# A graph block kernel: the first 70 of 196 edge groups as a dense weight matrix

## The diff under test

The matrix W is made dense for the first 70 groups (`NA`), whose targets lie in the first tiles, and both sums multiply it by `h` on TensorE. For the first 35 groups the targets must lie in tiles 0 and 1, for the next 35 in tiles 1 to 6 (`STREAMS`). For each of the two streams there is a table in HBM, `pair_dram`, whose rows are 128 floats: a row for each pair of a source node and a target tile.

- In `scattered_sum`, beside the first 150 groups, half as many "side" groups are prepared (72, `KG`): VectorE makes keys of (source, target tile), compares them within each quarter, and makes one-hot matrices; TensorE multiplies them; ScalarE copies the product and the goal indices into a record of 258 KB and writes it to HBM. SP also loads key lists and zeroes the two tables (80 DMAs of 320 KB). VectorE counts edges outside the allowed tiles; if there are any, `first_round` is 0 and the weights of the side groups are zero, so that the general loop does everything.
- In six stages between (`FEED`), GpSimd adds the records to the tables: for each record 4 indirect accumulating DMAs of 128 rows of 512 B, two for each stream; each waits until the one before it in its stream has landed (`add_pairs`). `summed_product` has 5 records, `norm_product` 6, `norm_to_rows` 6, `router` 10, `expert_ffn` 34 and `combine_message` 9, where a record holds one group of each stream (70 halves in two streams). In `expert_ffn` the first 44 tiles take 3 such adds each, between the gathers and the waits.
- In `segment_sum`, every engine's loop starts at round 10 where the matrix is used. SP loads for each of the 50 source tiles the rows of `h` and the rows of both tables (640 KB), and TensorE multiplies them into 4 PSUM banks, in steps laid after groups 1, 3 and 5 of rounds 11 to 26. At the end VectorE adds the banks to the sum.

```diff
+NQ = 10
+NA = NQ * RING
+STREAMS = ((0, 2), (1, 6))
+FEED = {"summed_product": (0, 5), "norm_product": (5, 11), "norm_to_rows": (11, 17), "router": (17, 27),
+        "expert_ffn": (27, 61), "combine_message": (61, HALVES)}
...
+def load_record(eng, c, f, n, r):
+    records = c.rec_dram[0:NA].rearrange("(s u) h p w -> p s (u h) w", s=2)
+    eng.dma_start(f.slots[r], records[:, :, bass.ds(n, 1), :].rearrange("p s a w -> p s (a w)")).then_inc(f.rec_in[r], 16)
+
+def add_pairs(pool, c, f, n, r, k, before):
+    s, j = k % 2, k // 2
+    if k == 0:
+        take(pool, f.rec_in[r], 16)
+    if not isinstance(n, int) or n or j:
+        pool.wait_ge(f.landed[s], n * 32 + j * 16)
+        pool.sem_inc(f.clear, 1)
+    if k == 1 and before is not None:
+        pool.sem_inc(f.rec_free[before], 1)
+    goal = f.slots[r][:, s, 2 * P:REC].bitcast(I32)
+    pool.indirect_dma_start(c.pair_dram[s], bass.IndirectOffsetOnAxis(ap=goal[:, j:j + 1], axis=0),
+                            f.slots[r][:, s, j * P:(j + 1) * P], None, compute_op=ALU.add).then_inc(f.landed[s], 16)
+
+def feed_all(pool, c, f, count):
+    R = len(f.slots)
+    for n in range(count):
+        for k in range(4):
+            add_pairs(pool, c, f, n, n % R, k, (n - 1) % R if n else None)
+    end_feed(pool, f, count)
...
 scattered_sum, SP
+                    if h % 2 == 0:
+                        key_lane(i, h // 2)
+                    else:
+                        blank_pairs(i - 2, 1, (h // 2, 3))
+                    if h == UN - 1:
+                        blank_pairs(i - 2, 0, (0, 1))
...
 scattered_sum, ACT
+            def side_beside(i, h):
+                if h % 2 == 0:
+                    return
+                r = h // 2
+                take(act, side_mixed)
+                take(act, record_out_of[r], 16)
+                act.copy(record[r][:, :, 2 * P:REC].bitcast(I32), goal_key[:, r, :].rearrange("p (h j) -> p h j", h=2))
+                chain(act, act.copy(record[r][:, :, 0:2 * P], mix[2][:].rearrange("p (h w) -> p h w", h=2)), small)
...
+                act.dma_start(c.rec_dram[bass.ds(i * SIDE + r - SIDE, 1)].rearrange("a h p w -> p (a h) w"), record[r]
+                              ).then_inc(record_out_of[r], 16)
...
 scattered_sum, PE
+                for j in range(G):
+                    mm = pe.matmul(mix[2][:, j * P:(j + 1) * P], same_key[r][:, j, :], key_picks[r][:, j, :], start=True, stop=True)
+                mm.then_inc(side_mixed, 1)
...
 scattered_sum, DVE
+            def side_prepare(i, r):
+                g = i * SIDE + r - SIDE
+                take(dve, key_lane_in[r], 16)
+                take(dve, side_free[r])
+                for j in range(G):
+                    ins = dve.scalar_tensor_tensor(same_key[r][:, j, :], key_lanes[r][:, j * P:(j + 1) * P], keys[:, bass.ds(g * G + j, 1)],
+                                                   c.not_after[:], ALU.is_equal, ALU.mult)
+                chain(dve, ins, v)
+                dve.sem_inc(key_lane_free[r], 1)
+                chain(dve, dve.tensor_reduce(seen_key[:], same_key[r], AX.X, ALU.add), v)
+                chain(dve, dve.scalar_tensor_tensor(moved_key[:], seen_key[:], 1.5, other_key[:, bass.ds(g * G, G)], ALU.is_gt, ALU.mult), v)
+                dve.scalar_tensor_tensor(goal_key[:, r, :], moved_key[:], float(MID), keys[:, bass.ds(g * G, G)], ALU.add, ALU.add)
+                for j in range(G):
+                    ins = ts(key_picks[r][:, j, :], c.iota[:], local[:, bass.ds(g * G + j, 1)], weight[:, bass.ds(g * G + j, 1)],
+                             ALU.is_equal, ALU.mult)
+                ins.then_inc(side_ready[r], 1)
...
 segment_sum
+            def step(t, d):
+                take(sp, step_free[d])
+                sp.dma_start(step_rows[d][:, 0:D], c.h_dram[bass.ds(t * P, P), :]).then_inc(step_in[d], 16)
+                at = D
+                for s in range(2):
+                    sp.dma_start(step_rows[d][:, at:at + WA[s]], pair_rows(c, s)[:, bass.ds(t * WA[s], WA[s])]).then_inc(step_in[d], 16)
+                    at += WA[s]
...
-            with pool.Fori(0, NG // RING):
+            with pool.Fori(first_round(pool), ROUNDS):
...
+            def block_step(d, first=False):
+                take(pe, step_in[d], 48)
+                rows = step_rows[d]
+                for m in range(KD):
+                    h = rows[:, m * P:(m + 1) * P]
+                    pe.matmul(near[m][:, 0:WA[0]], h, rows[:, D:D + WA[0]], start=first, stop=True, skip_group_check=True)
+                    pe.matmul(near[m][:, P:4 * P], h, rows[:, D + WA[0]:D + WA[0] + 3 * P], start=False, stop=True, skip_group_check=True)
+                    mm = pe.matmul(far[m][:, 0:WA[1] - 3 * P], h, rows[:, D + WA[0] + 3 * P:], start=first, stop=True, skip_group_check=True)
+                mm.then_inc(step_free[d], 1)
...
+            with pe.Fori(NQ + 1, ROUNDS - 1) as q:
+                for h in range(RING):
+                    group(q, h)
+                    if h % 2 == 1:
+                        block_step((1 + h // 2) % DS)
...
+            dve.wait_ge(block_summed, 1)
+            for m in range(KD):
+                for at, size, bank in ((0, 4 * P, near[m]), (4 * P, TOP * P - 4 * P, far[m])):
+                    here = c.T[:, m, at:at + size]
+                    dve.tensor_tensor(here, here, bank[:, 0:size], ALU.add).then_inc(v, 1)
...
 expert_ffn, POOL
+            def tile(q, s, pairs):
+                take(pool, y_done[s])
+                scatter(s, 0)
+                take(pool, in_ready[s])
+                gather(s, 0)
+                pairs(q, 3 * s)
+                pool.wait_ge(y_out[s], q * 32 + 16)
+                pool.sem_inc(y_free[s], 1)
+                scatter(s, 1)
+                gather(s, 1)
+                pairs(q, 3 * s + 1)
+                pool.wait_ge(y_out[s], q * 32 + 32)
+                pool.sem_inc(y_free[s], 1)
+                pairs(q, 3 * s + 2)
```

More of the change, by code:

```diff
@@ L64 @@
 CLAMPED = "node numbers are clamped to 0..N-1 before the ranges are made"
+ROUNDED = "the first round is 0 or NQ"
+NQ = 10
+NA = NQ * RING
+HALF = NA // 2
+SIDE = 3
+KG = -(-NA // SIDE) * SIDE
+KC = KG * G
+STREAMS = ((0, 2), (1, 6))
+TOP = max(t0 + w for t0, w in STREAMS)
+MID = 19200
+REC = 2 * P + 2
+HALVES = 2 * HALF
+ZW = 640
+FEED = {"summed_product": (0, 5), "norm_product": (5, 11), "norm_to_rows": (11, 17), "router": (17, 27),
+        "expert_ffn": (27, 61), "combine_message": (61, HALVES)}
+FEED_STEPS = 11
+FEED_SLOTS = 3
 def take(eng, sem, n=1):
@@ L534, in _ @@
                 act.wait_ge(c.blanked[k], 16)
-            in_order(act, ahead_of, now, lambda n: first_sum(3) if n == 1 else None, beside=x_beside)
+            for r in range(SIDE):
+                act.sem_inc(record_out_of[r], 16)
+            in_order(act, ahead_of, now, lambda n: first_sum(3) if n == 1 else None, beside=beside)
             act.wait_ge(x_read, 1)
+            for r in range(SIDE):
+                take(act, record_out_of[r], 16)
         @block.tensor
@@ L588, in x_beside, with side_beside, beside @@
                     mm.then_inc(x_summed, 1)
+            def side_beside(h):
+                if h % 2 == 0:
+                    return
+                r = h // 2
+                take(pe, side_ready[r])
+                take(pe, mix_free[2])
+                for j in range(G):
+                    mm = pe.matmul(mix[2][:, j * P:(j + 1) * P], same_key[r][:, j, :], key_picks[r][:, j, :], start=True, stop=True)
+                mm.then_inc(side_mixed, 1)
+            def beside(i, h):
+                x_beside(i, h)
+                if not isinstance(i, int):
+                    side_beside(h)
+                elif h == 3:
+                    take(pe, keys_set)
+                    take(pe, mix_free[2])
+                    for b in range(3):
+                        pe.transpose(mix[2][0:KT, b * P:(b + 1) * P], keys[:, b * KT:(b + 1) * KT], c.ident[:])
+                    pe.matmul(mix[2][:, 3 * P:3 * P + 1], c.ones[:], outside[:], start=True, stop=True).then_inc(keys_turned, 1)
             pe.wait_ge(c.router_in, 32)
@@ L669, in _ @@
             statistics()
-            in_order(dve, ahead_of, now)
+            in_order(dve, ahead_of, now, beside=beside)
     stage(nc, run, "scattered_sum")
@@ L740, in run @@
         acc = c.ps[0:3]
+        DS = 3
+        WA = [w * P for t0, w in STREAMS]
+        step_rows = [free[:, RING * G * D + 3 * GE + d * (D + sum(WA)):][:, 0:D + sum(WA)] for d in range(DS)]
+        near, far = c.ps[3:5], c.ps[5:7]
+        step_in, step_free, block_summed = [sem(f"step_in{d}") for d in range(DS)], [sem(f"step_free{d}") for d in range(DS)], sem("block_summed")
+        ROUNDS = NG // RING
+        SPREAD = (NB - 2) // 3
+        first_round = lambda eng: eng.value_load(c.first_round[0:1, 0:1], min_val=0, max_val=NQ)
         rings = lambda name: [sem(f"{name}{h}") for h in range(RING)]
@@ L971, in run @@
         two_added = sem("two_added")
```

(37 more changed lines are left out.)

239 lines of the change are left out of this document (210 added, 29 removed).

## What the kernel has to compute

```python
edge_index = jnp.stack([src, dst])
x = x + _L0_gnn_ref(_layernorm(x), src, dst, edge_weight, ...)        # part 1
x = x + _L0_ffn_ref(_layernorm(x)[None], ...)[0]                      # part 2: 8 experts, top 2
x = x + _L1_gnn_ref(_layernorm(x), edge_index, edge_weight, ...)      # part 3
x = x + _L1_ffn_ref(_layernorm(x)[None], ...)[0]                      # part 4

# in part 1: msgs = w * x[dst]; agg = segment_sum(msgs, src)
# in part 3, twice (h[src] are rows of a dense layer, the same edges and weights both times):
def _hconv(x, src, dst, ew, w1, b1, w2, b2, g, b):
    h = jax.nn.relu(x @ w1 + b1)
    msg = ew[:, None] * h[src]
    agg = jax.ops.segment_sum(msg, dst, num_segments=x.shape[0])
    h = agg @ w2 + b2
    return jax.nn.relu(_bn(h, g, b))
```

## Where the time went without the edit

| what | us |
|---|---|
| median of 3 runs | 5403.22 |
| lowest and highest | 5402.96, 5405.69 |
| the profiled execution: span, its own time | 5403.7 |
| POOL busy | 3105.3 (57%) |
| PE busy | 3775.3 (70%) |
| DVE busy | 2017.6 (37%) |
| ACT busy | 1956.5 (36%) |

### One profiled run, no edit

The page is one execution under the profiler, slowest core; times in us unless marked ns, Lnnn a source line. Parts: engine busy times, 40 slices in busy tenths (PEclk is TensorE's granted clock), DMA queues, the critical chain, the costliest instruction groups (busy, mean ns, idle before and its releaser), DMA issues. The chain is left out here.

```text
span 5403.7 us, 82597 instructions
## 1 busy us (share of the span) xinstructions
PE 3775.3 (70%) x19299; PEld 3215.4 (60%) x19306; DVE 2017.6 (37%) x5468; ACT 1956.5 (36%) x4823; POOL 3105.3 (57%) x2684
## 2 busy tenths in 40 slices
PE   3666666666657499999766666766556666665789
PEld 2555555555545388888655565666455566665567
DVE  6444444455547511111222222223422222224555
ACT  3222333332334222222343333333633333334543
POOL 5888888888840033333257777775177777772110
PEclk8777888888888799999877778788777777788899
DMA  8777766776670666666433333332133333331000
GB/s 248 88 88 88 88 88 88 88 87 88 87 186 25 171 184 185 185 184 184 119 103 102 102 102 101 103 101 78 64 103 101 103 102 102 103 101 34 24 16 25
DMA packets 373213, 569.87 MB, mean 105 GB/s; under 512 B 68039, under 2 KB 297099, under 8 KB 371188
## 3 DMA queue, kind: packets, MB, share of 16 engines
q0 software_dynamic: 210224, 344.84, 33.5%
q1 hardware_dynamic: 161652, 206.40, 12.4%
q10 hardware_dynamic: 1232, 17.43, 0.8%
HBM read 398.97 MB, written 169.49 MB: 105 GB/s over the span
## 5 line engine op out<-in xcount | busy, mean ns | idle before, releaser
L763 POOL DMA_INDIRECT A<-h_rows,segment_sum_idx x1568 | 1540.3, 982 | 699.3 <-issue 527.0
L800 PE MATMUL bank<-A 128*128 128x128 f32 x7808 | 1286.5, 338 | 758.7 <-PEq L70 757.9
L800 PEld LDWEIGHTS bank<-A 128*128 128x128 f32 x7808 | 1220.9, 249 | 824.5 <-issue 824.0
L448 POOL DMA_INDIRECT node_sums<-T,scattered_sum_idx x760 | 1181.6, 1555 | 241.6 <-issue 219.8
L779 ACT ACTIVATE A<-A,segment_sum_edge 128x256 f32<-128x256 f32 x1568 | 668.0, 496 | 1178.6 <-DMA A<-h_rows,segment_sum_idx 1178.6
L550 PE MATMUL bank<-X,T 128*128 x1952 | 624.1, 477 | 99.5 <-PEq L70 96.3
L544 PE MATMUL bank<-T 128*128 128x128 f32 x1952 | 346.1, 333 | 399.2 <-PEq L70 399.2
L828 DVE TENSOR_TENSOR T<-T,bank 128x256 f32 x488 | 205.3, 421 | 1104.0 <-DVEq L70 1104.0
L550 PEld LDWEIGHTS bank<-X,T 128*128 128x128 f32 x1952 | 456.9, 246 | 196.1 <-issue 121.1
L544 PEld LDWEIGHTS bank<-T 128*128 128x128 f32 x1952 | 305.5, 236 | 415.1 <-issue 410.7
L1641 POOL DMA_INDIRECT x_rows<-A,expert_ffn_ring_out x104 | 164.4, 1581 | 500.7 <-DMA x_rows<-A,expert_ffn_ring_out 258.5
(11 more groups left out here) (328 smaller groups left out, 4267.4 us busy)
## 6 DMA issues: line engine op xcount, KB each, us to landing
T<-in_L_ffn_W SPq DMA_DIRECT2D x52, 1024.0 KB
A<-in_L_ffn_W SPq DMA_DIRECT2D x52, 1024.0 KB
T<-src_lanes SPq DMA_DIRECT2D x196, 128.0 KB, 3.3
A<-h_rows,segment_sum_idx POOLq DMA_INDIRECT x1568, 2.8
A<-node_sums SPq DMA_DIRECT2D x36, 512.0 KB, 6.4
node_sums<-A ACTq DMA_DIRECT2D x2, 6528.0 KB, 30.6
h_rows<-A SPq DMA_DIRECT2D x50, 256.0 KB, 2.1
node_sums<-T,scattered_sum_idx POOLq DMA_INDIRECT x784, 4.0
```

Of the source, the lines that this page charges most:

```text
L448: pool.indirect_dma_start(c.sum_dram[at % COPIES], bass.IndirectOffsetOnAxis(ap=idx[:, h % LR, j:j + 1], axis=0), msg[:, h % LR * G + j, : ...
L763: pool.indirect_dma_start(msg[:, h * G + j, :], None, c.h_dram, bass.IndirectOffsetOnAxis(ap=idx[:, h, j:j + 1], axis=0)).then_inc(landed[ ...
L800: mm = pe.matmul(acc[s][:, k * P:(k + 1) * P], msg[:, h * G + j, k * P:(k + 1) * P], hot[:, s, j, :], start=(j == 0), stop=(j == G - 1))
```

## Forecast, written ahead of the run

GpSimd was taken to bound both sums (784 gathers each) and `scattered_sum`. Terms: 5403.7 - 716.8 (gathers saved) + 24 (sums' overhead) + 25 (`scattered_sum`) + 65 (records in six stages) = 4801 us, range 4725 to 4940.

## On the chip

The edit saved 10.2% of the run time.

The changed kernel takes 4852.8 us (4849.0 to 4861.8, 4 runs) and the kernel before, on the same chip, 5404.5 us (5403.0 to 5412.5, 4 runs). The ratio is 0.898, 95% interval 0.8968 to 0.8993. I had forecast 4801 us in a range of 4725 to 4940: right in direction and kind, 52 us too good (46 by the spans).

What follows compares the result with a forecast made beforehand.

Steps and rivals of the forecast that it cites:

- The gathers: Both sums: each loses 280 gathers of 1.280 us, 358.4 us, in both 716.8 us, if TensorE can carry the steps.
- 12 us of overhead for each sum: Both sums: 8 us of TensorE stalls plus 4 us for VectorE's four adds at the end; 24 us in both.
- the stalls of 8 us: Each sum: stalls from a slow TensorE stretch outlasting the three groups that ScalarE runs ahead; ends 0 and 70 us.
- TensorE in the sums: Each sum: at full clock, 321 us of remaining work plus 189 of steps, 510 us, fit into 504 gathers, 649 us.
- The rival in which it binds: Both sums: TensorE's clock stays mixed, costing 70 us for each sum instead of 8, time 4925; chance 0.14.
- The step's price by columns: TensorE in the sums: 2048 columns, 8 times 0.473 us at full clock, 3.78 us a step, 189 us for 50.
- my ends of 0 and 90: `scattered_sum`: limits around the 25 us taken; 0 if waits stay 16.3 us, 90 for 0.6 us on each of 150 groups.
- VectorE is full: Rival in `scattered_sum`: 0.7 us more for each of 150 groups, 105 us in place of 25, time 4881; chance 0.09.
- The records in quiet: Six stages between: 4.55 us from add to add without traffic, so a record of four adds takes 9.1 us.
- the price beside weight loads: Record stages in traffic: 7.92 us from add to add, 15.8 us for a record of four adds.
- It fits by a quarter of a microsecond: `expert_ffn`: GpSimd's chain with three pair adds takes 14.75 us of a 15.0 us tile; 12 us over 44 tiles taken.
- The rival (119): GpSimd binds `expert_ffn`: second add also takes 7.9 us, chain 17.7 against 15.0, 119 us instead of 12, 4908; chance 0.11.

## Afterwards

### Why the prediction was right, and where it was not

- **The gathers.** -692.8 forecast, -706.9 measured. 560 gathers fewer at 1.280 us stand as worked out. Of the 12 us of overhead for each sum 4 and 6 came (666.7 against 1021.0 - 358.4 = 662.6, and 667.3 against 661.5): the stalls of 8 us did not.
- **TensorE in the sums.** 510 us at full clock forecast, 531 measured at 0.93. The rival in which it binds (0.14) fell; the steps doubled show how far off it was, about 67 us of 667. The step's price by columns, 3.78, was 3.44.
- **`scattered_sum`.** This is the step that failed: 25 us taken, 80.7 measured, inside my ends of 0 and 90. I called GpSimd the bound and asked of VectorE and of the landings whether each fits on average. Both did. VectorE was busy 100 of the 200 us from 1000 us on and is busy 133 now. Its wait before the comparison, which I took for all of its free time, fell from 61.8 us to 21.2 (below), where 2.06 us for each of 25 groups would have left 10. The median landing rose by 0.2 us. What was lost shows in the waits and not in these means: an add may land three steps, 5.6 us, after it starts. With the transfers alone 134 of the 760 adds waited, where 47 had in the kernel before, and the longest landing of the 760 went from 6.7 to 7.7 us. So the tail stood at the limit, and 5.6 minus 4.0 was no reserve. Of the rival "VectorE is full" (+105, 0.09) the size was near, the cause at most in part: VectorE still idles a third of the time, the engines' work alone gives 44 us without telling VectorE from TensorE and ScalarE, the transfers alone give 107, both 75 to 81.
  VectorE's comparison in the changed kernel, 1000 to 1200 us (busy, mean ns | idle before):

```profile
L788 DVE SCALAR_TENSOR_TENSOR T<-T,edges,not_after 128x128 f32<-128x128 int16 x100 | 28.4, 345 | 21.2 <-DVEq L87 21.2
```

- **The records in quiet.** 9.1 us for a record forecast from 1 KB rows, 8.3 measured, so `norm_product` and `norm_to_rows` came out 7 us better. The Trainium skill, page DMA: Bandwidth & Descriptors, section Anatomy of one DMA — SWDGE (gpsimd) path, holds that most of a small DMA's time is fixed; by its formula the smaller rows save an estimated 0.15 us of each wait. From add to add in a stream it is about 4.15 against 4.55 us, so 0.4 was saved; the direction agrees, the formula gives less than half.
- **`router`.** 16 forecast, 28.6 measured. I had 3.2 records in 50 us of stores at 15.8 us each, the price beside weight loads. Beside the two stores they were two in 55 us. A price taken from one kind of traffic was used for a heavier one. The eight records left (32 adds) took 65 us, where 9.1 each would have made 73. The forecast's own terms, 4 + 50 + 62 against 98.6, give 17 and not 16.
- **`summed_product`, `combine_message`.** 10 and 18 forecast, 14.3 and 18.1 measured.
- **`expert_ffn`.** 12 forecast, 2.2 measured. "It fits by a quarter of a microsecond" was right in a way that could be tested: the fourth add of a tile costs 2.0 us, 88 in all. The rival (119) fell: the second add did not take 7.9 us in every tile, and the waits for landed pair adds were 11.4 us in all.
- **The rest.** 4.6 us that I had at nothing, behind and between the sums, stay unexplained.

The overruns of the six stages sum to 65 both in the forecast and in the trace, by errors that cancel. The 46 us that the forecast's sum lacks are 56 of `scattered_sum` and 5 of the rest, less 14 of the sums.

### What to carry to other kernels

Where an engine waits for transfers that may take n steps, look in the trace before at the share that is already late. Here it said more than the median: 47 of 760 adds were late, and each kind of traffic tried alone cost about 2 us for each MB. Extra work on an idle engine is best dealt out by its chained adds for each tile and not by the engine's busy share: one and a half a tile were free here, and two cost 88 us. When two causes hold the same engine, take each away and put each in alone, for the differences need not add. And know first how far apart the same stage ends in kernels that all hold it: here 12 us, as much as one subtraction (the blanks) showed.

### What the runs showed that was not expected

- The transfers alone slow the stage more (107 us) than the transfers with the engines' work beside them (75).
- An accumulating add of 64 KB, landed in 3.3 us at the median in `norm_product` and `norm_to_rows`, took up to 19.8 us beside a store of 6.4 MB.
- TensorE's granted clock in the last third of the same sum was 0.84 without the block steps (69% busy) and 0.93 with them (84%); with the steps doubled it was 0.97 at 90%.
